# Query and key blocks of an attention layer: a block's weights split in every second step, from two buffers loaded a block ahead

## The chip, the core and the metric

The kernel runs on one core of a Trainium2 chip. Its engines each run a queue of their own in order and meet through semaphores: TensorE (PE: matmuls and transposes), VectorE (DVE), ScalarE (ACT), GpSimd (POOL) and SyncE (SP, which here issues DMA transfers). The metric is device time in microseconds of one execution. The profile is one execution taken by the hardware profiler; its times are counted from the first instruction of the span.

## The reference, cut to what matters

The input is 32 sequences of 32 tokens of 512 numbers (1024 tokens). A first layer (a per-sequence projection and a mixture of 16 experts) is added to it, giving x1. The second layer is attention over a paged cache, followed by a projection with low-rank experts. The part in question is the head of the second layer:

```python
q = einsum('bsd,ed->bse', x, Wq).reshape(bsz, seqlen, HQ, D)   # HQ = 32, D = 128
k = einsum('bsd,ed->bse', x, Wk).reshape(bsz, seqlen, HK, D)   # HK = 8
v = einsum('bsd,ed->bse', x, Wv).reshape(bsz, seqlen, HK, D)
q = _rope(_rmsnorm(q, q_norm_w), pos)
k = _rope(_rmsnorm(k, k_norm_w), pos)
```

`_rmsnorm` divides each head's 128 numbers by the root of their mean square and multiplies by a weight; `_rope` multiplies by cosines, and adds the swapped halves times sines.

## The kernel before

The kernel is written by hand, engine by engine; the order in each queue is the order of the program. Its stages are the first layer with its experts, the gathering of the routed rows into x1, the value projections, the query and key stage, the attention and the last projections.

The weights of the three projections are twelve blocks of 512 columns: two for values (blocks 0 and 1), eight for queries, two for keys. Tokens are eight tiles of 128 (`g`, G = 8), the contraction is four chunks of 128 (`k`, KC = 4). To keep the precision of float32, each operand is split into a high part (rounded to fp32r) and a low part (the rest), and a product is made of three matmuls (`project`, L1101): high by high, high by low, low by high, so twelve matmuls of 128x512 a tile. A block's weights are split chunk by chunk: ScalarE writes the high part (`split_hi`, L717), VectorE subtracts it from the raw block and writes the low part (`split_lo`, L1544). `w_hi` and `w_lo` have two slots, for the block in use and the next.

The query and key stage runs ten blocks `n` of eight tiles `g`; step `t = n * 8 + g`. In step t

- TensorE projects tile t + 3 (L1105 to L1107) into one of four PSUM banks, and then transposes tile t, four 128x128 transposes (L1129), after VectorE's sum of tile t;
- ScalarE takes the root of the mean squares of tile t + 1 (L780), copies the transposed tile t - 1 out to `stage` (L788), squares tile t + 3 with sums (four times L773), and then may make one `split_hi`;
- VectorE takes the reciprocal of the root (L1601), normalises tile t (L1603), adds the two products of tile t - 1 (`rotate_sum`, L1617), multiplies tile t by the cosines (`rotate_first`, L1611), and then may make one `split_lo`;
- GpSimd multiplies the swapped halves of tile t by the sines, in two instructions (L589, L591), once tile t is normalised;
- SyncE stores `stage` to `rope_dram`, in the last blocks fetches pages of the cache for the attention, and loads the raw weights of a coming block (`load_block`, L360).

In every block but the last, ScalarE splits one chunk of the next block in each of the steps g = 0 to 3, and VectorE in g = 1 to 4. There is one raw buffer, `wblk` (`wstage`): block n + 2 of the stage is loaded in step g = 4 of block n, when block n + 1 is split. The second value block has a raw buffer of its own, `v1_blk`, which is the memory of `q_all`; after its split this memory is free until the attention's first queries come into it, in the last block of the stage.

Of the kernel before, what the change touches and what calls it, by code (L numbers as in the profile page):

```python
# [39 lines left out]
G = T // P  # L40
BG = P // S
KC = H // P
# [10 lines left out]
NPP, PSIZE = 16, 32  # L53
# [4 lines left out]
NV_BLK = HK * D // H  # L58
NQ_BLK = HQ * D // H
# [22 lines left out]
DMA = 16  # L82


def build(nc, x, condition, page_table, seqlens, cond_w, gate_wt, gate_bias, experts, k_pages, v_pages, wqkv, wo,
# [3 lines left out]
    with ctx:  # L89
        def sb(name, shape, dt=F32):  # L90
            return ctx.enter_context(nc.sbuf_tensor(name, shape, dt))

        def sem(name):
            return ctx.enter_context(nc.semaphore(name))
# [110 lines left out]
        wblk = wstage[:, :].rearrange("p (k n) -> p k n", k=KC)  # L205
# [3 lines left out]
        query_lo = nc.alloc_sbuf_tensor_at("query_lo", [P, 2, NQ_BLK, P], F32R, offset=q_at)  # L209
        q_sb = [q_all[:, i * NQ_BLK * P:(i + 1) * NQ_BLK * P].rearrange("p (n t) -> p n t", n=NQ_BLK) for i in range(2)]  # L210
        v1_blk = q_all[:, :].rearrange("p (k n) -> p k n", k=KC)
        stage_at = nc.sbuf_base
        stage = sb("stage", [P, 2, 512])
        mask_all = sb("mask_all", [P, 2 * LK])
# [55 lines left out]
        x1t_done, x1t_ready, x1_stored = map(sem, ("x1t_done", "x1t_ready", "x1_stored"))  # L270
        norm_in, tab_ready, trig_arg, trig_done = map(sem, ("norm_in", "tab_ready", "trig_arg", "trig_done"))
        wblk_in, v1_in, whi_done, wsplit_done, xhi_done = map(sem, ("wblk_in", "v1_in", "whi_done", "wsplit_done", "xhi_done"))
        tile_hi_done, tile_split_done, xgt_hi_done = map(sem, ("tile_hi_done", "tile_split_done", "xgt_hi_done"))
        vproj_done, vstage_ready = sem("vproj_done"), sem("vstage_ready")
        vstored = [sem(f"vstored{s}") for s in range(2)]
# [31 lines left out]
        ROPE_BLK = NQ_BLK + NK_BLK  # L307
# [33 lines left out]
        def _(sp):  # L341
# [15 lines left out]
                sp.dma_start(wexp[:, e, :], experts[e + 1, :, :]).then_inc(wexp_in[e], DMA)  # L357


            def load_block(n, split=None):  # L360
                if split is not None:
                    sp.wait_ge(wsplit_done, split)
                sp.dma_start(wblk, wqkv[n, :, :, :] if isinstance(n, int) else
                             wqkv[bass.ds(n, 1), :, :, :].rearrange("o p k n -> (o p) k n")).then_inc(wblk_in, DMA)

            load_block(0)
            sp.wait_ge(weights_ready, 1)
# [17 lines left out]


            load_block(NV_BLK, KC)
            for g in range(G):
                for n in range(NV_BLK):
                    t = g * NV_BLK + n  # L390
                    sp.wait_ge(vstage_ready, t + 1)
                    sp.dma_start(vnew_dram[g * P:(g + 1) * P, n * 512:(n + 1) * 512], stage[:, n, :]).then_inc(vstored[n], DMA)
# [14 lines left out]
            def load_pages(slot, pages, first, last, last_value=NPP):  # L407
                load_keys(slot, pages, first, last)
                load_values(slot, pages, first, min(last, last_value))

            def page_numbers(b):
                at = ptab[0:1, b * NPP:(b + 1) * NPP] if isinstance(b, int) else ptab[0:1, bass.ds(b * NPP, NPP)]
                return nc.values_load_multi_w_load_instructions(at, engines=[mybir.EngineType.SP], min_val=0, max_val=63)[1]
# [1 line left out]

            sp.wait_ge(acc_done, ADDS)
            sp.dma_start(x1_dram.rearrange("(g p) n -> p g n", p=P), acc[:, :, :]).then_inc(x1_stored, DMA)
            load_block(NV_BLK + 1, (NV_BLK + 1) * KC)

            def load_new_values(b, slot):  # L420
                v = vnew_dram[b * S:(b + 1) * S, :] if isinstance(b, int) else vnew_dram[bass.ds(b * S, S), :]
# [2 lines left out]
            def load_new(b, slot):  # L424

                rope = rope_dram[b] if isinstance(b, int) else rope_dram[bass.ds(b, 1)].rearrange("o d n t -> (o d) n t")
                sp.dma_start(q_sb[slot][:, :, :], rope[:, 0:NQ_BLK, :]).then_inc(q_in[slot], DMA)
                sp.dma_start(k_sb[slot][:, NPP, :].rearrange("p (n t) -> p n t", n=NK_BLK), rope[:, NQ_BLK:ROPE_BLK, :])\
                    .then_inc(kq_in[slot], DMA)

            def store_rope(n, load=False, prefetch=None, new=False):

                if prefetch is not None:
                    slot, first, last = prefetch
                    pages = page_numbers(slot)
                for g in range(G):
                    sp.wait_ge(rstage_ready, n * G + (g + 1))
                    dst = (rope_dram[g * BG:(g + 1) * BG, :, n, :].rearrange("b d t -> d b t") if isinstance(n, int) else  # L440
                           rope_dram[g * BG:(g + 1) * BG, :, bass.ds(n, 1), :].rearrange("b d o t -> d b (o t)"))
                    sp.dma_start(dst,
                                 stage[:, g % 2, :].rearrange("p (b t) -> p b t", b=BG)).then_inc(rstored[g % 2], DMA)
                    if load and g == KC:
                        load_block(n + (NV_BLK + 2), n * KC + (NV_BLK + 2) * KC)
                    if prefetch is not None:
                        load_pages(slot, pages, first + (last - first) * g // G, first + (last - first) * (g + 1) // G,
                                   NPP - PPC if slot == 1 else NPP)
                    if new and g == 2:

                        sp.wait_ge(rstored[0], (n * (G // 2) + 1) * DMA)
                        for slot_new in range(2):
                            sp.wait_ge(vstored[slot_new], NV_BLK * G // 2 * DMA)
                        for slot_new in range(2):
                            load_new(slot_new, slot_new)
                            load_new_values(slot_new, slot_new)

            with sp.Fori(0, ROPE_BLK - 5) as n:
                store_rope(n, load=True)
            for n in range(ROPE_BLK - 5, ROPE_BLK - 1):  # L460
                slot, half = divmod(n - (ROPE_BLK - 5), 2)
                store_rope(n, n + 2 < ROPE_BLK, (slot, half * NPP // 2, (half + 1) * NPP // 2))
            store_rope(ROPE_BLK - 1, new=True)


# [182 lines left out]
        def _(act):  # L648
# [65 lines left out]
            def split_hi(k, slot, loaded=None, block=wblk):  # L714
                if loaded is not None:
                    act.wait_ge(*loaded)
                nc.scalar.activation(w_hi[slot][:, k, :], block[:, k, :], ACT.Copy).then_inc(whi_done, 1)  # L717
# [73 lines left out]

            act.wait_ge(pool_step, 2)

            def rope_block(n, other, first=False, final=False):

                for g in range(G):
                    t = n * G + g
                    if g < G - 1 or not final:
                        root(t + 1, (g + 1) % 2)
                    if g >= 1 or not first:  # L800
                        rope_out(t - 1, (g - 1) % 2, None if first and g < 3 else n * (G // 2) + (g - 1) // 2)
                    if g < G - 3 or not final:
                        square(t + 3, g + 3)
                    if g < KC and not final:
                        split_hi(g, other, (wblk_in, n * DMA + 3 * DMA) if g == 0 else None)

            for t in range(2):
                square(t, t, first=True)
            root(0, 0)
            square(2, 2)  # L810
            rope_block(0, 1, first=True)
            with act.Fori(0, (ROPE_BLK - 2) // 2) as h:
                rope_block(h * 2 + 1, 0)
                rope_block(h * 2 + 2, 1)
            rope_block(ROPE_BLK - 1, 0, final=True)
            rope_out(ROPE_BLK * G - 1, 1, ROPE_BLK * G // 2 - 1)


# [508 lines left out]
        def _(dve):  # L1327
# [91 lines left out]
            slot, tokens = by_group(rt_slot), rt_tokens  # L1419
# [122 lines left out]
            def split_lo(b, k, slot, block=wblk):  # L1542
                dve.wait_ge(whi_done, b * KC + (k + 1))
                nc.vector.tensor_tensor(w_lo[slot][:, k, :], block[:, k, :], w_hi[slot][:, k, :], ALU.subtract)\  # L1544
                    .then_inc(wsplit_done, 1)
# [37 lines left out]
            for n in range(G * TOPK):  # L1583
                g, k = divmod(n, TOPK)
# [6 lines left out]
            x_low(G - 1)  # L1591
            for k in range(KC):
                split_lo(NV_BLK, k, 0)


            heads = lambda a, slot: a[:, slot, :].rearrange("p (j d) -> p j d", j=REP)
# [19 lines left out]
                dve.wait_ge(rs_done, t + 1)  # L1616
                nc.vector.tensor_tensor(rc[:, slot, :], rc[:, slot, :], rs[:, slot, :], ALU.add).then_inc(rope_done, 1)  # L1617

            def rope_block(n, other, tab, first=False, final=False):

                for g in range(G):
                    t = n * G + g
                    normalise_heads(t, g)
                    if g >= 1 or not first:
                        rotate_sum(t - 1, (g - 1) % 2)
                    rotate_first(t, g, tab, first and g < 2)
                    if 1 <= g <= KC and not final:
                        split_lo(n + (NV_BLK + 1), g - 1, other)

            dve.wait_ge(tab_ready, 2)  # L1630
            rope_block(0, 1, 0, first=True)
# [1 line left out]
                rope_block(h * 2 + 1, 0, 0)  # L1633
                rope_block(h * 2 + 2, 1, 0)
            for n in range(NQ_BLK - 1, ROPE_BLK):
                rope_block(n, (n + 1) % 2, n // NQ_BLK, final=n + 1 == ROPE_BLK)
            rotate_sum(ROPE_BLK * G - 1, 1)


# [129 lines left out]
            for first in range(0, G, 3):  # L1769
                n = min(3, G - first)  # L1770
# [91 lines left out]
```

## Time and profile before

| | us |
|---|---|
| median of the three runs | 1605.63 |
| lowest and highest run | 1598.41, 1605.64 |
| the profiled execution, its own time | 1596.78 |
| its span, first to last instruction | 1594.3 |
| TensorE busy in the span | 1493.5 (94%) |
| VectorE busy | 1185.0 (74%) |
| ScalarE busy | 919.9 (58%) |
| GpSimd busy | 586.0 (37%) |

The busy share is an average over stages with different limits. A matmul is pipelined and its end is modelled, so TensorE can read as busy while its next instruction could have started earlier; the distance between starts of the same instruction in neighbouring steps is the surer reading. In the rows, an idle time in square brackets stands just before the instruction, with what ended it.

### The profile page before, as it was taken

How to read it: one execution, taken by the hardware profiler on the slowest of the kernel's cores; microseconds unless marked ns; L12 is line 12 of the kernel's file. 1: busy time of each engine (PE TensorE's matmuls, PEld its weight loads, DVE VectorE, ACT ScalarE, POOL GpSimd, SP SyncE). 2: the span in 40 equal slices, each digit the busy share in tenths (PEclk: the TensorE clock that was granted, in tenths of full speed). 3: DMA queues.
4: the chain of work that ended last, by engine and by line, in shares of the span. 5: the costliest groups of instructions: out<-in, count | busy, mean ns of one | idle time of the engine just before them, and what ended most of it. 6: DMA issues, size and time to landing. Idle time of an engine off the chain costs nothing.

```text
span 1594.3 us, 33021 instructions
## 1 busy us (share of the span) xinstructions
PE 1493.5 (94%) x9230; PEld 1268.2 (80%) x9231; DVE 1185.0 (74%) x2269; ACT 919.9 (58%) x2618; POOL 586.0 (37%) x537
## 2 busy tenths in 40 slices
PE   4999999995999999988999999999999999899898
PEld 3556666664777777767999999999999999788686
DVE  2667767776378888886888888888888888455663
ACT  2225556561366565556778787878787877223241
POOL 3012222215256666673444444444444442000200
PEclk9999999997999999997999999999999999999999
DMA  6414666326643436553888898888898895577531
GB/s 204 158 53 165 214 212 234 129 93 199 203 127 100 127 116 201 167 159 111 258 271 299 273 294 288 285 278 282 284 291 285 286 320 185 180 258 248 189 118 53
DMA packets 222402, 326.74 MB, mean 205 GB/s; under 512 B 22483, under 2 KB 162291, under 8 KB 218436
## 3 DMA queue, kind: packets, MB, share of 16 engines
q1 hardware_dynamic: 178196, 208.86, 41.0%
q0 software_dynamic: 24528, 84.78, 16.4%
q10 hardware_dynamic: 19552, 31.60, 5.4%
q8 instruction: 58, 0.95, 0.2%
q14 instruction: 68, 0.56, 0.1%
HBM read 266.57 MB, written 58.59 MB: 204 GB/s over the span
## 4 chain that ended last, share of the span: by engine, by line
PE 80%; DVE 5%; issue 4%; ACT 4%; DMA 4%; SPq 2%; POOL 1%; ACTq 1%; DVEq 0%; POOLq 0%
PE ps L1191 13%; PE ps L1177 7%; PE ps L1007 5%; PE ps L1105 4%; PE ps L1107 4%; PE ps L1106 4%; PE ps L1166 4%; PE ps L1164 4%; PE ps L1165 4%; PE ps L1193 3%; PE ps L1231 3%; PE ps L1232 3%; PE ps L1233 3%; PE ps L1031 3%; PE ps L1033 2%
## 5 line engine op out<-in xcount | busy, mean ns | idle before, releaser
L1191 PE MATMUL ps<-stage,cache 128*128 128x128 f32 x2048 | 270.3, 275 | 0.6 <-DVE ot_sb L1675 0.5
L1191 PEld LDWEIGHTS ps<-stage,cache 128*128 128x128 f32 x2048 | 250.9, 192 | 1.1 <-issue 1.0
L610 POOL DMA_INDIRECT cache<-in_v_pages,value_rows x120 | 134.7, 1123 | 232.4 <-PE ps L1193 203.1
L1661 DVE TENSOR_TENSOR key_lo<-cache,key_hi 128x544 fp32r<-128x544 f32 x256 | 203.0, 794 | 3.4 <-ACT key_hi L848 3.4
L822 ACT ACTIVATE p_all<-p_all,negmax 128x544 f32<-128x544 f32 x256 | 187.5, 733 | 3.3 <-DVE negmax L1647 3.3
L1647 DVE CUSTOM_DVE_ANT_0 p_all<-ps,mask_all 128x544 f32<-128x544 f32 x256 | 183.1, 716 | 3.5 <-POOL mask_all L629 2.1
L832 ACT ACTIVATE stage<-ps 128x256 f32<-128x256 f32 x256 | 98.4, 385 | 130.2 <-PE ps L1178 123.3
L1164 PE MATMUL ps<-key_hi,query_hi 128*128 128x288 f32 (+1 forms) x512 | 169.6, 331 | 3.3 <-DVE key_lo L1661 3.3
L1105 PE MATMUL ps<-w_hi,x_hi 128*128 128x512 f32 x384 | 158.7, 413 | 6.2 <-DVE x_lo L1578 5.2
L848 ACT ACTIVATE key_hi<-cache 128x544 fp32r<-128x544 f32 x256 | 163.7, 640 | 0.9 <-DMA cache<-in_k_pages 0.9
L1177 PE MATMUL ps<-ident,p_all 128*128 128x128 f32 x1024 | 155.4, 275 | 6.0 <-ACT p_all L822 6.0
L1504 DVE TENSOR_TENSOR w_lo<-cache,w_hi 128x1024 fp32r<-128x1024 f32 x94 | 114.6, 1220 | 58.9 <-ACT w_hi L683 57.1
L1671 DVE COPY stage<-ps 128x256 f32<-128x256 f32 x256 | 108.2, 423 | 63.8 <-PE ps L1178 63.6
L773 ACT ACTIVATE mask_all<-ps 128x128 f32<-128x128 f32 x320 | 84.3, 278 | 115.7 <-PE ps L1107 115.6
L1107 PE MATMUL ps<-w_hi,x_lo 128*128 128x512 f32 x384 | 151.0, 393 | 0.0
L1106 PE MATMUL ps<-w_lo,x_hi 128*128 128x512 f32 x384 | 149.9, 390 | 0.0
L1166 PE MATMUL ps<-key_lo,query_hi 128*128 128x288 f32 (+1 forms) x512 | 149.6, 292 | 0.0
L1165 PE MATMUL ps<-key_hi,query_lo 128*128 128x288 f32 (+1 forms) x512 | 148.2, 289 | 0.0
L589 POOL TENSOR_TENSOR p_all<-cache,ot_sb 128x256 f32<-128x256 f32 x80 | 88.0, 1099 | 126.7 <-DVE cache L1603 126.7
L1177 PEld LDWEIGHTS ps<-ident,p_all 128*128 128x128 f32 x1024 | 120.3, 142 | 8.8 <-ACT p_all L822 8.5
L683 ACT ACTIVATE w_hi<-cache 128x1024 fp32r x94 | 94.3, 1051 | 42.6 <-issue 36.1
L620 POOL TENSOR_TENSOR query_lo<-q_all,query_hi 128x512 fp32r<-128x512 f32 x64 | 82.8, 1294 | 91.2 <-ACT query_hi L839 91.1
(240 smaller groups left out, 3574.0 us busy)
## 6 DMA issues: line engine op xcount, KB each, us to landing
cache<-in_k_pages SPq DMA_DIRECT2D x512, 128.0 KB
cache<-in_experts SPq DMA_DIRECT2D x16, 1536.0 KB, 7.4
rope_dram<-stage SPq DMA_DIRECT2D x80, 256.0 KB, 2.5
q_all<-rope_dram SPq DMA_DIRECT2D x32, 512.0 KB, 4.0
arena<-o_dram SPq DMA_DIRECT2D x30, 448.0 KB, 3.9
arena<-inverse_dram SPq DMA_DIRECT2D x30, 448.0 KB, 4.8
routed_dram<-arena ACTq DMA_DIRECT2D x47, 256.0 KB, 2.0
wstage<-in_wqkv SPq DMA_DIRECT2D x11, 1024.0 KB, 5.6
```

The source lines that it names most:

```text
L822: nc.scalar.activation(p_sb[n % RING][:, :], p_sb[n % RING][:, :], ACT.Exp, bias=negmax[:, n % RING:n % RING + 1], scale=-1.0, accum_out=r ...
L848: nc.scalar.activation(key_hi[n % RING][:, :].rearrange("p (c k) -> p c k", k=PSIZE), k_sb[slot][:, :, hk * PSIZE:(hk + 1) * PSIZE], ACT.C ...
L1105: mm(bank(s), x_hi[:, k, group], w_hi[slot][:, k, :], start=k == 0, stop=False)
L1106: mm(bank(s), x_hi[:, k, group], w_lo[slot][:, k, :], start=False, stop=False)
L1107: last = mm(bank(s), x_lo[:, k, group], w_hi[slot][:, k, :], start=False, stop=k == KC - 1)
L1164: mm(to, q_hi, high, start=True, stop=False)
L1165: mm(to, q_lo, high, start=False, stop=False)
L1166: last = mm(to, q_hi, low, start=False, stop=True)
L1177: transpose(dst, p[:, c * P:(c + 1) * P], ident[:, :])
L1191: mm(bank(6)[:, 0:P], v_sb[slot][:, c, hk * D:(hk + 1) * D], pt_sb[n % 2][:, c * P:(c + 1) * P], start=c == 0, stop=False)
L1647: nc.vector.tensor_tensor_reduce(out=p_sb[n % RING][:, :], in0=ps[n % 2][:, FIRST:FIRST + LK], in1=mask[slot][:, :], scale=1.0, scalar=3.0 ...
L1661: nc.vector.tensor_tensor(key_lo[:, slot, :, keys], k_sb[slot][:, :, keys], key_hi[n % RING][:, :].rearrange("p (c k) -> p c k", k=PSIZE), ...
```

## The change

The raw weights get two buffers in turn, `wblk` for even and `v1_blk` for odd blocks of the stage, each with its own semaphore, and block n + 3 is loaded in step g = 4 of block n. Splits are made in even steps only. ScalarE makes chunks 2 and 3 of the next block in g = 0 and 2, and chunks 0 and 1 of the block after it in g = 4 and 6 (`w_hi` of the block in use may be overwritten from g = 4 on, as its last tile is then projected). VectorE makes chunks 1, 2 and 3 of the next block in g = 0, 2 and 4 and chunk 0 of the block after it in g = 6, so each low part follows its high part by two steps. Ahead of the stage ScalarE splits chunks 0 and 1, and VectorE chunk 0, of the stage's second block, which is now loaded before the value projections; the load waits until the second value block's low parts are done, which frees its buffer. TensorE's, GpSimd's and all other work is as before.

```diff
+        rope_blk = [wblk, v1_blk]
+        blk_in = [wblk_in, v1_in]
...
-            def load_block(n, split=None):
+            def load_block(n, split=None, buf=0):
                 if split is not None:
                     sp.wait_ge(wsplit_done, split)
-                sp.dma_start(wblk, wqkv[n, :, :, :] if isinstance(n, int) else
-                             wqkv[bass.ds(n, 1), :, :, :].rearrange("o p k n -> (o p) k n")).then_inc(wblk_in, DMA)
+                sp.dma_start(rope_blk[buf], wqkv[n, :, :, :] if isinstance(n, int) else
+                             wqkv[bass.ds(n, 1), :, :, :].rearrange("o p k n -> (o p) k n")).then_inc(blk_in[buf], DMA)
...
             load_block(NV_BLK, KC)
+            load_block(NV_BLK + 1, NV_BLK * KC, 1)
             for g in range(G):
...
-            load_block(NV_BLK + 1, (NV_BLK + 1) * KC)
+            load_block(NV_BLK + 2, (NV_BLK + 1) * KC)
...
-                    if load and g == KC:
-                        load_block(n + (NV_BLK + 2), n * KC + (NV_BLK + 2) * KC)
+                    if load is not None and g == KC:
+                        load_block(n + (NV_BLK + 3), n * KC + (NV_BLK + 2) * KC, load)
...
-            with sp.Fori(0, ROPE_BLK - 5) as n:
-                store_rope(n, load=True)
+            store_rope(0, load=1)
+            with sp.Fori(0, (ROPE_BLK - 6) // 2) as h:
+                store_rope(h * 2 + 1, load=0)
+                store_rope(h * 2 + 2, load=1)
...
-            def rope_block(n, other, first=False, final=False):
+            def rope_block(n, other, landed, first=False, final=False):
...
-                    if g < KC and not final:
-                        split_hi(g, other, (wblk_in, n * DMA + 3 * DMA) if g == 0 else None)
-
+                    if g in (0, 2) and not final:
+                        split_hi(g // 2 + 2, other, None, rope_blk[other])
+                    if g in (4, 6) and landed is not None:
+                        split_hi(g // 2 - 2, 1 - other, (blk_in[1 - other], landed) if g == 4 else None, rope_blk[1 - other])
+
+            for k in range(2):
+                split_hi(k, 1, (v1_in, 2 * DMA) if k == 0 else None, v1_blk)
             for t in range(2):
                 square(t, t, first=True)
...
             for k in range(KC):
                 split_lo(NV_BLK, k, 0)
+            split_lo(NV_BLK + 1, 0, 1, v1_blk)
...
-                    if 1 <= g <= KC and not final:
-                        split_lo(n + (NV_BLK + 1), g - 1, other)
+                    if g in (0, 2, 4) and not final:
+                        split_lo(n + (NV_BLK + 1), g // 2 + 1, other, rope_blk[other])
+                    if g == G - 2 and not last:
+                        split_lo(n + (NV_BLK + 2), 0, 1 - other, rope_blk[1 - other])
```

## Rows read from the trace of the kernel before

**Rows 1.** The page: the chain that ended last, shares of the span by engine.

```profile
PE 80%; DVE 5%; issue 4%; ACT 4%; DMA 4%; SPq 2%; POOL 1%; ACTq 1%; DVEq 0%; POOLq 0%
```

**Rows 2.** Three stretches: first block, next seven, ninth. Columns: us; busy us per engine.

```profile
446.01:473.55 27.54, 26.25 (x129) 20.68 (x129) 23.82 (x37) 15.12 (x76) 16.92 (x16) 1.00 0.35 107
473.55:670.10 196.55, 185.34 (x898) 144.66 (x897) 167.28 (x253) 116.32 (x588) 125.92 (x113) 1.00 0.48 143
670.10:698.14 28.04, 26.48 (x129) 20.69 (x129) 23.88 (x37) 16.61 (x84) 18.05 (x17) 1.00 0.49 136
```

**Rows 3.** TensorE in order of time, the fifth block's transposes and one projection's start.

```profile
557.75 0.65 PE L1129 MATMUL ps<-ident,p_all 128*128 128x128 f32 x4
561.87 0.66 PE L1129 MATMUL ps<-ident,p_all 128*128 128x128 f32 x4 [0.73 <-DVE p_all L1617]
...
569.27 0.66 PE L1129 MATMUL ps<-ident,p_all 128*128 128x128 f32 x4 [0.28 <-DVE p_all L1617]
569.68 0.47 PE L1105 MATMUL ps<-w_hi,x_hi 128*128 128x512 f32 x1
...
572.97 0.66 PE L1129 MATMUL ps<-ident,p_all 128*128 128x128 f32 x4 [0.28 <-DVE p_all L1617]
...
579.43 0.60 PE L1129 MATMUL ps<-ident,p_all 128*128 128x128 f32 x4
...
582.62 0.60 PE L1129 MATMUL ps<-ident,p_all 128*128 128x128 f32 x4
```

**Rows 4.** Groups of instructions by line, from 446.01 to 698.14 us.

```profile
L1129 PE MATMUL ps<-ident,p_all 128*128 128x128 f32 x288 | 45.5, 280 | 15.7 <-DVE p_all L1617 15.7
L1544 DVE TENSOR_TENSOR w_lo<-wstage,w_hi 128x512 fp32r<-128x512 f32 x36 | 30.7, 853 | 15.1 <-ACT w_hi L717 15.0
L717 ACT ACTIVATE w_hi<-wstage 128x512 fp32r<-128x512 f32 x36 | 23.3, 648 | 0.0
```

**Rows 5.** ScalarE in order of time: squares and root, with and without a split between.

```profile
569.03 0.28 ACT L773 ACTIVATE mask_all<-ps 128x128 f32<-128x128 f32 x1 [1.36 <-PE ps L1107]
...
570.57 0.31 ACT L780 ACTIVATE rms<-ssq,eps 128x4 f32<-128x4 f32 x1
...
572.73 0.28 ACT L773 ACTIVATE mask_all<-ps 128x128 f32<-128x128 f32 x1 [1.36 <-PE ps L1107]
...
573.75 0.32 ACT L780 ACTIVATE rms<-ssq,eps 128x4 f32<-128x4 f32 x1
```

**Rows 6.** VectorE and GpSimd in order of time, the same block.

```profile
560.32 0.17 DVE L1601 RECIPROCAL rinv<-rms 128x4 f32<-128x4 f32 x1
...
562.37 1.18 POOL L591 TENSOR_TENSOR p_all<-cache,ot_sb 128x256 f32<-128x256 f32 x1
...
562.96 1.15 DVE L1544 TENSOR_TENSOR w_lo<-wstage,w_hi 128x512 fp32r<-128x512 f32 x1
...
564.02 0.17 DVE L1601 RECIPROCAL rinv<-rms 128x4 f32<-128x4 f32 x1
...
571.42 0.17 DVE L1601 RECIPROCAL rinv<-rms 128x4 f32<-128x4 f32 x1
...
572.23 0.68 DVE L1617 TENSOR_TENSOR p_all<-p_all 128x512 f32<-128x512 f32 x1
...
574.09 0.18 DVE L1601 RECIPROCAL rinv<-rms 128x4 f32<-128x4 f32 x1
```

**Rows 7.** VectorE and ScalarE in order of time, ahead of the stage.

```profile
368.93 2.49 DVE L1544 TENSOR_TENSOR w_lo<-q_all,w_hi 128x512 fp32r<-128x512 f32 x4
...
436.30 0.28 ACT L773 ACTIVATE mask_all<-ps 128x128 f32<-128x128 f32 x1 [3.50 <-PE ps L1107]
...
441.82 0.18 DVE L1601 RECIPROCAL rinv<-rms 128x4 f32<-128x4 f32 x1 [8.68 <-ACT rms L780]
```

**Rows 8.** DMA issues by line: KB each, median us to landing.

```profile
wstage<-in_wqkv SPq DMA_DIRECT2D x11, 1024.0 KB, 5.6
```

**Rows 9.** One stretch of the gathers: columns as in rows 2, then clock, DMA share.

```profile
375.00:380.00 5.00, 1.11 (x4) 0.71 (x4) 2.90 (x4) 0.60 (x1) 3.78 (x5) 0.50 0.68 193
```

More of the change, by code:

```diff
@@ L429, in load_new, with store_rope @@
                     .then_inc(kq_in[slot], DMA)
-            def store_rope(n, load=False, prefetch=None, new=False):
+            def store_rope(n, load=None, prefetch=None, new=False):
                 if prefetch is not None:
@@ L456, in store_rope @@
                             load_new_values(slot_new, slot_new)
-            with sp.Fori(0, ROPE_BLK - 5) as n:
-                store_rope(n, load=True)
+            store_rope(0, load=1)
+            with sp.Fori(0, (ROPE_BLK - 6) // 2) as h:
+                store_rope(h * 2 + 1, load=0)
+                store_rope(h * 2 + 2, load=1)
             for n in range(ROPE_BLK - 5, ROPE_BLK - 1):
                 slot, half = divmod(n - (ROPE_BLK - 5), 2)
-                store_rope(n, n + 2 < ROPE_BLK, (slot, half * NPP // 2, (half + 1) * NPP // 2))
+                store_rope(n, (n + 1) % 2 if n + 3 < ROPE_BLK else None, (slot, half * NPP // 2, (half + 1) * NPP // 2))
             store_rope(ROPE_BLK - 1, new=True)
@@ L810, in _ @@
             square(2, 2)
[L811 to L815, printed above, removed]
+            rope_block(0, 1, 3 * DMA, first=True)
+            with act.Fori(0, NQ_BLK // 2 - 1) as h:
+                rope_block(h * 2 + 1, 0, h * DMA + 3 * DMA)
+                rope_block(h * 2 + 2, 1, h * DMA + 4 * DMA)
+            for n in range(NQ_BLK - 1, ROPE_BLK):
+                rope_block(n, (n + 1) % 2, (n // 2 + 3) * DMA if n + 2 < ROPE_BLK else None, final=n + 1 == ROPE_BLK)
             rope_out(ROPE_BLK * G - 1, 1, ROPE_BLK * G // 2 - 1)
@@ L1617, in rotate_sum, with rope_block @@
                 nc.vector.tensor_tensor(rc[:, slot, :], rc[:, slot, :], rs[:, slot, :], ALU.add).then_inc(rope_done, 1)
-            def rope_block(n, other, tab, first=False, final=False):
+            def rope_block(n, other, tab, first=False, last=False, final=False):
                 for g in range(G):
@@ L1635, in _ @@
             for n in range(NQ_BLK - 1, ROPE_BLK):
-                rope_block(n, (n + 1) % 2, n // NQ_BLK, final=n + 1 == ROPE_BLK)
+                rope_block(n, (n + 1) % 2, n // NQ_BLK, last=n + 2 >= ROPE_BLK, final=n + 1 == ROPE_BLK)
             rotate_sum(ROPE_BLK * G - 1, 1)
```

## Prediction

> **What bounds the kernel now.** I read four views in this order: the chain that ended last, to see which engine sets the time; the stretches of the query and key stage, to see how long a block takes; TensorE's order of time, to see where in a block its time goes; and the same steps on ScalarE, VectorE and GpSimd, to see who holds TensorE up. The chain is 80% TensorE [rows 1]. In the stage itself TensorE reads as busy for 26.5 of the 28.04 us of a block [rows 2], so at first sight there is little to win; but a matmul's end is modelled, and the distance between steps says more. A block has eight steps. On TensorE a step is a projection of one 128-token tile (twelve matmuls, for the tile three steps ahead) and four transposes of the current tile. In one block the transposes start at 557.75, 561.87, two steps on at 569.27, then at 572.97, two steps on at 579.43, then at 582.62 [rows 3]: distances of 4.12, three of 3.70, then 3.23 and 3.19. The long steps are the ones with weight splits in them, and ahead of their transposes TensorE waits for VectorE's sum, L1617 (15.7 us over the nine blocks as the waits are counted [rows 4]). Without waits a step takes 3.19 (579.43 to 582.62). Nine blocks take 27.54 + 196.55 + 28.04 = 252.13 us [rows 2]; 72 steps at 3.19 would take 229.7. So 22.4 us is all that placing the splits can win.
>
> **Why a split step is long.** Three engines work in a ring, each strictly in its own order. ScalarE squares a tile when its projection ends, then (in a split step) makes a high part, then takes the next root; VectorE takes the reciprocal of that root, multiplies, and only then adds the previous tile's rotated halves; TensorE transposes that sum and only then starts the next projection. The links, from [rows 3, 5, 6]: squares to root 1.02 us (572.73 to 573.75), or 1.54 with a high split between (569.03 to 570.57); root to reciprocal 0.34 (573.75 to 574.09); reciprocal to sum 0.81 (571.42 to 572.23); sum to transposes 0.74 (572.23 to 572.97); transposes to the next first matmul 0.41 (569.27 to 569.68); that matmul to the squares of its tile 3.05 (569.68 to 572.73). Squares of one tile thus lead, one turn of the ring later, to the squares of the tile two steps on: there are two rings, one for even and one for odd steps. A turn without a split is 1.02 + 0.34 + 0.81 + 0.74 + 0.41 + 3.05 = 6.37 us, just what TensorE itself needs for two steps (2 x 3.19 = 6.38). That the unsplit ring has no slack decides this case.
>
> In the long steps VectorE's low split stands in the ring too, as it waits for the high split made just before it: squares at 569.03, transposes at 572.97, so 3.94 + 0.41 + 3.05 = 7.40 us for two steps, the measured 3.70 each.
>
> **The change, part by part.**
>
> *High splits in even steps only.* Of the 36 inside the stage 34 stay; two go ahead of it. Each still stands between squares and root, and adds 0.52 (1.54 less 1.02) to its ring. All of them now fall into the even ring: 1.54 + 0.34 + 0.81 + 0.74 + 0.41 + 3.05 = 6.89 us per two steps, 3.445 a step. ScalarE idles 1.36 us a step [rows 5], but before the squares, not between them and the root, so that idle time hides nothing. In the old order the odd ring was held as well, but only for four steps of eight. Now the even ring is held in all eight.
>
> *Low splits in even steps, two steps behind their high split.* This removes the wait for ScalarE (15.0 us over 36 [rows 4]). What is left is the split's place on VectorE, straight behind the first rotation. The trace has just that case in the second long step of a block: nothing is named that the split at 562.96 waited for, yet the reciprocals on its two sides stand 3.70 apart (560.32 to 564.02), against 2.67 without a split (571.42 to 574.09) [rows 6]. It took 1.15 us, because GpSimd's second product was running from 562.37 for 1.18 us [rows 6], where a split costs 0.62 when four run in a row (2.49 us for four [rows 7]). I take 3.70. It delays the odd reciprocal, one step after the even ring's. The longest way through both: squares to even reciprocal 1.54 + 0.34 = 1.88, then 3.70 to the odd one, 0.81 + 0.74 = 1.55 to its transposes, 0.41, one plain TensorE step 3.19, and 3.05 to the next squares of the same parity: 13.78 us in four steps, again 3.445. With an unhindered split (2.67 + 0.62 = 3.29 from reciprocal to reciprocal) this way would be shorter, and the even ring would still give 3.445. So the even ring is the floor. I take 3.45 a step, distances alternating at about 3.24 and 3.65.
>
> *Three splits moved ahead of the stage.* Two high splits stand before the first squares, where ScalarE waits 3.50 us, and one low split before the first reciprocal, where VectorE waits 8.68 [rows 7]. They need 2 x 0.52 and 0.62, so I take nothing. Without that cover they would cost 1.7. The low split now in step 0 runs while GpSimd makes the first tile's products; it can cost from 0 to 0.6 (one unhindered split), and I take 0.3.
>
> *The block loaded earlier.* Blocks now come into two buffers, each some eight steps before its first split instead of four. ScalarE did not wait for a block before (no idle time ahead of L717 [rows 4]), and 5.6 us to landing [rows 8] leaves room in either order. SyncE's queue has as many loads, one of them further forward: the 1024 KB of the second block leave once the second value block's low splits are done, at 371.42 (368.93 + 2.49 [rows 7]). Queued behind that wait are the stores of the new values, which are not ready before the first projection. But the load then runs beside GpSimd's gathers of the routed rows, and there VectorE adds as each gather lands, while TensorE, busy 1.11 us of five, waits for the sums [rows 9]. The trace does not show such a load in this place. Bounds: 0, if the DMA engines have room beside the gathers, and 5.6, the load's whole time to landing [rows 8]. They are 68% busy there [rows 9], so a third of their time is free, and I take 1.0, near the lower end. The Trainium skill (DMA: Bandwidth & Descriptors, Issuing engines are not separate DMA queues) says that transfers started by different engines share the same 16 DMA engines and interleave. By that rule the gathers pay, up to the 5.6 us; no run here shows how much.
>
> **The sum.** First block: 8 x 3.45 = 27.60 against 27.54, +0.06. Seven blocks: 56 x 3.45 = 193.20 against 196.55, -3.35. Ninth block (splits up to its fifth step): 5 x 3.45 + 3 x 3.19 = 26.82 against 28.04, -1.22. Stage start +0.3, gathers +1.0. Together -3.2 us. The profiled execution took 1596.78 us (a span of 1594.3), which makes 1593.6. The median of the three runs shown, 1605.63, lies 0.55% above that execution; -0.20% of it gives **1602.4 us**.
>
> **Rivals.**
>
> *The splits find room and every step runs at 3.19.* Then -22.4 + 1.3 = -21.1 us, 1584.5. For it: VectorE alone would manage, as 3.70 + 2.67 = 6.37 for two steps. Against it: ScalarE takes the root after the split, so 0.52 has no place to go in a ring of 6.37. This needs the root not to wait for the split.
>
> *VectorE's split costs more than the row.* If a split straight behind the rotation were first held until GpSimd's second product ends (562.37 + 1.18 = 563.55) and then took its 1.15 us on top, the next reciprocal would come at 564.70, x = 4.38 us after the last. At x the stage runs at (10.08 + x)/4 = 3.615 a step, and over the 69 steps of the sum that is 69 x (3.615 - 3.45) = 11.4 us more: +8.2 us, 1613.9. It decides from x = 4.37 on. For it: all 35 low splits left in the stage now stand in that place. Against it: the row with just this order gives 3.70, once in each of nine blocks. The Trainium skill (SBUF — State Buffer, Who interferes with whom) says that a VectorE instruction with two SBUF inputs is held until a GpSimd instruction that reads SBUF has finished. By that rule the split waits for the second product and then runs at its own speed, and so costs what the row shows, not more.
>
> *The gathers pay the load in full.* +4.6 on my sum: +1.4 us, 1607; no measurable difference either.
>
> *The change does nothing here.* If the 7.40 ring had another cause than the split's wait, steps would stay at 3.50 on average: +1.3 us, 1607.
>
> **How the numbers follow.** About 0.5% (8 us) is what a measurement of this kernel can tell from no change; the runs shown spread by 7.2 us. Chances: my forecast 0.66, all splits hidden 0.08, slower VectorE 0.08, gathers in full 0.10, nothing 0.08. My case has its own width: 0.03 a step over 69 steps is 2.1 us, the gathers -1 to +4.6, and the runs' scatter reaches 7.2 below the median shown. The low end is 1591 (my case at its best and half the scatter more), the high end 1609 (gathers in full, with the step at its worst). That leaves the first two rivals outside. Faster by over 0.5%: 0.19 (the first rival, and scatter on a gain of 0.2%); within 0.5%: 0.68; slower: 0.13 (the second rival and scatter).
>
> **What would show each step.** The transposes should start at distances near 3.24 and 3.65 in turn through all split blocks, 27.6 us a block; TensorE's wait for L1617 falls to about half of 15.7, as only every second step is above 3.4. VectorE's low splits should all last near 1.15 with no wait for L717. Squares to root should stay at 1.54 in even steps, 1.02 in odd. The start of the first value projection shows what the gathers paid. Steps of 3.19 beside high splits would refute the ring; two reciprocals around a low split further apart than 3.70 would refute my price for VectorE.

## The result, and the profile after

Ten runs of each kernel, taken together: 1595.69 us after (1591.12 to 1599.31), 1603.11 before (1598.41 to 1606.77), ratio 0.9952 [0.9936, 0.9967]. In square brackets stands a ratio's 95% interval. Measured a second time, later: 1594.50 us, ratio 0.9977 [0.9960, 0.9993]; the unchanged kernel beside it gave 1.0010 [0.9993, 1.0027]. The change gains about a quarter of a per cent by the one and half a per cent by the other; the two intervals together reach from 0.07 to 0.64%. The forecast, 1602.4, was 6.7 us too high, inside its range and on the right side.

The profiled execution after took 1597.21 us, a span of 1595.5. That is 1.2 us *longer* than the span of before, although the medians say 7.4 shorter: two single executions can't be compared end to end at this size. What repeats is the stage. It moved from 252.13 us [rows 2] to 248.13, and in a second profile of each kernel from 252.49 to 247.88.

The three stretches of the stage after (first block, next seven, ninth; columns as in [rows 2]: us, then busy us of TensorE, its weight loads, VectorE, ScalarE, GpSimd, then clock, DMA share, GB/s):

```profile
444.04:471.69 27.65, 26.45 (x129) 20.68 (x129) 25.17 (x37) 15.26 (x78) 18.05 (x17) 1.00 0.37 113
471.69:665.58 193.89, 185.92 (x896) 144.12 (x897) 175.66 (x253) 116.18 (x591) 125.95 (x113) 1.00 0.48 140
665.58:692.17 26.59, 26.05 (x128) 20.77 (x129) 22.97 (x35) 15.25 (x81) 18.04 (x17) 1.00 0.53 138
```

The first block lost 0.11 us, the seven gained 2.66 and the ninth 1.45. TensorE's busy time in them stayed as it was (238.1 us before, 238.4 after); what fell is the time between its steps. Its transposes, in order of time in the middle of the stage (start, us, and in brackets the idle time before and what ended it):

```profile
558.01 0.61 PE L1139 MATMUL ps<-ident,p_all 128*128 128x128 f32 x4
561.67 0.66 PE L1139 MATMUL ps<-ident,p_all 128*128 128x128 f32 x4 [0.31 <-DVE p_all L1628]
564.93 0.60 PE L1139 MATMUL ps<-ident,p_all 128*128 128x128 f32 x4
568.53 0.66 PE L1139 MATMUL ps<-ident,p_all 128*128 128x128 f32 x4 [0.23 <-DVE p_all L1628]
571.79 0.64 PE L1139 MATMUL ps<-ident,p_all 128*128 128x128 f32 x4
```

Distances of 3.66, 3.26, 3.60, 3.26: a long and a short step in turn, where before one block held 4.12, three of 3.70 and then short ones [rows 3]. The step of 4.12 is gone, but so are most of the steps of 3.19. The groups of the stage by line (busy us, mean ns, idle before and what ended it):

```profile
L1139 PE MATMUL ps<-ident,p_all 128*128 128x128 f32 x288 | 45.5, 280 | 11.4 <-DVE p_all L1628 11.4
L1554 DVE TENSOR_TENSOR w_lo<-q_all,w_hi 128x512 fp32r<-128x512 f32 x18 | 22.0, 1224 | 0.0
L1554 DVE TENSOR_TENSOR w_lo<-wstage,w_hi 128x512 fp32r<-128x512 f32 x16 | 19.6, 1224 | 0.0
```

The low splits no longer wait for ScalarE (15.0 us in [rows 4], now nothing), but each takes 1.22 us instead of a mean of 0.85: VectorE's busy time went up by 8.4 us in the seven blocks. Why they are slow, and who still holds TensorE, stands in the order of time of ScalarE, VectorE and GpSimd over two steps:

```profile
568.34 0.28 ACT L778 ACTIVATE mask_all<-ps 128x128 f32<-128x128 f32 x1 [1.39 <-PE ps L1117]
569.35 0.65 ACT L722 ACTIVATE w_hi<-wstage 128x512 fp32r<-128x512 f32 x1
569.87 0.31 ACT L785 ACTIVATE rms<-ssq,eps 128x4 f32<-128x4 f32 x1
570.21 0.18 DVE L1612 RECIPROCAL rinv<-rms 128x4 f32<-128x4 f32 x1 [0.60 <-ACT rms L785]
571.03 0.68 DVE L1628 TENSOR_TENSOR p_all<-p_all 128x512 f32<-128x512 f32 x1
571.99 0.28 ACT L778 ACTIVATE mask_all<-ps 128x128 f32<-128x128 f32 x1 [1.32 <-PE ps L1117]
572.27 1.18 POOL L596 TENSOR_TENSOR p_all<-cache,ot_sb 128x256 f32<-128x256 f32 x1
572.78 1.22 DVE L1554 TENSOR_TENSOR w_lo<-wstage,w_hi 128x512 fp32r<-128x512 f32 x1
573.00 0.31 ACT L785 ACTIVATE rms<-ssq,eps 128x4 f32<-128x4 f32 x1
573.92 0.17 DVE L1612 RECIPROCAL rinv<-rms 128x4 f32<-128x4 f32 x1
```

Squares to root is 1.53 us with the high split between (568.34 to 569.87) and 1.01 without (571.99 to 573.00). In the even step VectorE waits 0.60 us for that root, while ScalarE had idled 1.39 us ahead of its squares: idle time on the wrong side of the link. Reciprocal to reciprocal around the low split is 3.71. The low split begins at 572.78, 0.67 us before GpSimd's product ends at 573.45, and ends 0.55 after it.

### The profile page after: what moved, and what is told of

Same layout as the page of the kernel before. It is cut to its first block, busy times and chain, and to the rows that moved or that the text cites. A ratio compares the mean times of both kernels' runs of the same rounds, so it can differ in the third digit from the quotient of the medians.

```text
span 1595.5 us, 32951 instructions
## 1 busy us (share of the span) xinstructions
PE 1493.3 (94%) x9230; PEld 1267.0 (79%) x9231; DVE 1195.7 (75%) x2269; ACT 918.8 (58%) x2618; POOL 586.6 (37%) x537
## 4 chain that ended last, share of the span: by engine, by line
PE 75%; DVE 7%; DMA 5%; issue 4%; ACT 4%; SPq 3%; POOL 1%; ACTq 1%; DVEq 0%; POOLq 0%
PE ps L1201 12%; PE ps L1187 6%; PE ps L1017 5%; PE ps L1176 4%; PE ps L1174 4%; PE ps L1175 3%; PE ps L1115 3%; PE ps L1117 3%; PE ps L1116 3%; PE ps L1203 3%; PE ps L1241 3%; PE ps L1243 3%; PE ps L1242 3%; PE ps L1041 2%; PE ps L1043 2%
## 5 line engine op out<-in xcount | busy, mean ns | idle before, releaser
L1115 PE MATMUL ps<-w_hi,x_hi 128*128 128x512 f32 x384 | 158.6, 413 | 4.9 <-DVE x_lo L1588 3.9
L1116 PE MATMUL ps<-w_lo,x_hi 128*128 128x512 f32 x384 | 150.0, 391 | 0.0
```

The costliest lines, as they stand in the source:

```text
L1115: mm(bank(s), x_hi[:, k, group], w_hi[slot][:, k, :], start=k == 0, stop=False)
L1116: mm(bank(s), x_hi[:, k, group], w_lo[slot][:, k, :], start=False, stop=False)
```

## The experiments

My theory: the high split, standing between squares and root, sets the pace of the even ring, 3.445 us a step; VectorE's low split holds only the odd steps. The first rival is that VectorE, dearer by its slow low splits, sets the pace. The second question is what the load beside the gathers and the start of the stage cost. In the edits shown, `...` marks lines left out.

**No low splits in the stage.**

```diff
-split_lo(n + (NV_BLK + 1), g // 2 + 1, other, rope_blk[other])
+dve.wait_ge(whi_done, (n + (NV_BLK + 1)) * KC + (g // 2 + 2))
+dve.sem_inc(wsplit_done, 1)
...
```

> This kernel is the changed one with the 35 low splits inside the query and key stage left out (VectorE only counts them done), so the low parts of those blocks are stale. Ring theory (the high split between squares and root sets the pace of every second step, 6.89 us per two steps): nothing changes, distances still 3.24 and 3.65 in turn, the stage from its first to its 73rd transposes stays at 247 to 248 us (248.13 in the changed kernel, 252.13 before). VectorE theory (the low split behind the first rotation, 3.70 between reciprocals, sets the pace): the distances fall to 3.19, the stage to about 230, some 18 us less.

Stage 247.38 us, against 248.13; total 1596.12, ratio to before 0.9972 [0.9956, 0.9988]. TensorE's transposes of this kernel, in order of time:

```profile
553.56 0.66 PE L1139 MATMUL ps<-ident,p_all 128*128 128x128 f32 x4 [0.29 <-DVE p_all L1628]
556.82 0.60 PE L1139 MATMUL ps<-ident,p_all 128*128 128x128 f32 x4
560.53 0.66 PE L1139 MATMUL ps<-ident,p_all 128*128 128x128 f32 x4 [0.37 <-DVE p_all L1628]
563.79 0.60 PE L1139 MATMUL ps<-ident,p_all 128*128 128x128 f32 x4
567.43 0.66 PE L1139 MATMUL ps<-ident,p_all 128*128 128x128 f32 x4 [0.29 <-DVE p_all L1628]
```

The pattern stays: 3.26, 3.71, 3.26, 3.64. Thirty-five instructions of 1.22 us, 43 us of VectorE's work, were worth 0.75 us of the stage, and nothing in its seven middle blocks (193.89 us after), where VectorE's busy time fell from 175.66 to 146.22 us:

```profile
473.77:667.73 193.96, 185.41 (x897) 145.81 (x896) 146.22 (x225) 116.16 (x589) 126.40 (x113) 1.00 0.47 140
```

So VectorE's low splits are not what sets the pace here: the ring with the high split keeps it without them. That does not make them free. The prediction gave VectorE's way through both rings the same length, 13.78 us in four steps, and of two ways of equal length taking away one shows nothing. The bracket still names VectorE's sum, as it did before: in this kernel it is the last messenger of the ring, not its cause.

**No high splits in the stage.**

```diff
-split_hi(g // 2 + 2, other, None, rope_blk[other])
+act.sem_inc(whi_done, 1)
...
```

> This kernel is the changed one with the 34 high splits inside the stage left out (ScalarE only counts them done), so the high parts of those blocks are stale; the low splits stay. Ring theory: the ring of the even steps falls to 6.37 us; what is left is the way through one low split in four steps, 1.02 + 0.34 + 3.70 + 1.55 + 0.41 + 3.19 + 3.05 = 13.26 us, 3.315 a step: one long step of about 3.65 in four, the others 3.19 to 3.25, the stage at 238, 10 us less than in the changed kernel. VectorE theory: nothing changes, 248.

Stage 238.91 us, 9.22 less than after; total 1586.38, ratio 0.9925 [0.9903, 0.9947]. Its transposes:

```profile
553.20 0.60 PE L1141 MATMUL ps<-ident,p_all 128*128 128x128 f32 x4
556.47 0.66 PE L1141 MATMUL ps<-ident,p_all 128*128 128x128 f32 x4
559.72 0.60 PE L1141 MATMUL ps<-ident,p_all 128*128 128x128 f32 x4
563.19 0.66 PE L1141 MATMUL ps<-ident,p_all 128*128 128x128 f32 x4
566.45 0.60 PE L1141 MATMUL ps<-ident,p_all 128*128 128x128 f32 x4
```

3.27, 3.25, 3.47, 3.26: 13.25 us in four steps. The high splits, with 22 us of work, were worth 9.2; ScalarE is the engine that was idle 40% of the stage. What is left above 3.19 fits VectorE's way through both rings: the prediction's 13.78 for four steps without its 0.52 is 13.26, and VectorE is busy for 223.9 of the 238.9 us. The length agrees in every block (26.6 us, the ninth 26.1). The spread that I had expected, one long step in four, stands in the first block (3.25, 3.22, 3.18, 3.63); further on the long step shrinks, to 3.40 in the seventh block, and its neighbours grow by as much.

**The same high splits, made one step later and ahead of the squares.** No work is left out.

```diff
+if g in (1, 3) and not final:
+    split_hi(g // 2 + 2, other, None, rope_blk[other])
...
 square(t + 3, g + 3)
-if g in (0, 2) and not final:
-    split_hi(g // 2 + 2, other, None, rope_blk[other])
...
```

> The changed kernel with all its work, but ScalarE makes each high split one step later and ahead of that step's squares instead of behind the squares: in the time in which it waits for the projection to end. Ring theory: the same as with the high splits left out, one long step in four, the stage at 238, the whole kernel 10 us (0.6%) faster than the changed one. VectorE theory: 248, no change. A theory that ScalarE is short of time as such: no change either, since it does as much work in each two steps.

Stage 238.87 us, total 1589.23, ratio 0.9934 [0.9914, 0.9955]. ScalarE and TensorE of this kernel in order of time:

```profile
557.86 0.66 ACT L722 ACTIVATE w_hi<-q_all 128x512 fp32r<-128x512 f32 x1
559.55 0.28 ACT L778 ACTIVATE mask_all<-ps 128x128 f32<-128x128 f32 x1 [1.03 <-PE ps L1117]
560.57 0.31 ACT L785 ACTIVATE rms<-ssq,eps 128x4 f32<-128x4 f32 x1
```

The split now lies in the idle time ahead of the squares, of which 1.03 us is still left, and squares to root is 1.02 (559.55 to 560.57). The stage is as long as with no high splits at all (238.91): outside the link they cost nothing. The low splits now follow their high part by one step instead of two.

**The root taken straight behind its own tile's squares**, two steps earlier, so that the split stands behind the root.

```diff
-if g < G - 1 or not final:
-    root(t + 1, (g + 1) % 2)
...
 square(t + 3, g + 3)
+root(t + 3, (g + 3) % 2)
...
```

> The changed kernel with all its work and the splits where the change puts them, but ScalarE takes the root of a tile straight behind that tile's squares and not behind the next tile's squares. Ring theory: the ring then runs over three steps instead of two, 6.89 us against the 9.57 that TensorE needs for three, so a split is hidden by more than 2.6 us; VectorE alone needs 3.70 + 2.67 = 6.37 for two steps, just under TensorE's 6.38. All steps at 3.19 to 3.25, the stage at 230 to 233, the whole kernel 15 to 18 us (about 1%) faster than the changed one. VectorE theory: the low split still sets the pace, 248, no change.

Stage 230.40 us, total 1576.55, ratio 0.9863 [0.9843, 0.9883], the fastest version here. TensorE, and the other three engines around one split step:

```profile
550.23 0.60 PE L1137 MATMUL ps<-ident,p_all 128*128 128x128 f32 x4
553.44 0.60 PE L1137 MATMUL ps<-ident,p_all 128*128 128x128 f32 x4
556.63 0.60 PE L1137 MATMUL ps<-ident,p_all 128*128 128x128 f32 x4
559.84 0.60 PE L1137 MATMUL ps<-ident,p_all 128*128 128x128 f32 x4
...
557.68 1.19 POOL L596 TENSOR_TENSOR p_all<-cache,ot_sb 128x256 f32<-128x256 f32 x1
558.00 0.30 ACT L785 ACTIVATE rms<-ssq,eps 128x4 f32<-128x4 f32 x1
558.21 0.62 ACT L722 ACTIVATE w_hi<-wstage 128x512 fp32r<-128x512 f32 x1
558.86 0.69 DVE L1552 TENSOR_TENSOR w_lo<-wstage,w_hi 128x512 fp32r<-128x512 f32 x1 [0.59 <-ACT w_hi L722]
```

Every step takes 3.19 to 3.21, the short step of [rows 3], and no idle time stands before the transposes. All splits are in, so the rival "every step at 3.19" had the right price and the right condition: the root must not wait for the split. Freed of the ring, VectorE runs ahead until it waits 0.59 us for a high split, which costs nothing. That low split begins as GpSimd's product ends (558.87), and takes 0.69 us instead of 1.22 (the low splits of this stage have means of 0.77 and 0.81 us, one for each buffer).

**The early root in the old order**, the kernel before with that edit alone.

> The kernel before with its four splits in a row and one raw buffer, but with the root of a tile taken straight behind that tile's squares, ahead of the high split. Ring theory: here the low split waits for the high split made behind the squares just before it, so VectorE's reciprocal still stands behind the squares of the newest tile: the split steps keep 3.70 or a little more, the stage stays at 252 to 256, no gain. The lag of two steps between a high split and its low split, which the change brings, is then what makes the early root worth its 18 us. Rival: the root's place alone is the trouble, the old order of splits is as good as the new: the stage falls to 230 to 233.

Slower by 0.43%: total 1605.67, ratio to before 1.0043 [1.0027, 1.0060], stage 257.84, somewhat more than I had expected. Its split steps:

```profile
564.32 0.62 ACT L717 ACTIVATE w_hi<-wstage 128x512 fp32r<-128x512 f32 x1
564.97 0.69 DVE L1542 TENSOR_TENSOR w_lo<-wstage,w_hi 128x512 fp32r<-128x512 f32 x1 [3.86 <-ACT w_hi L717]
565.58 0.17 DVE L1599 RECIPROCAL rinv<-rms 128x4 f32<-128x4 f32 x1
567.13 0.66 PE L1127 MATMUL ps<-ident,p_all 128*128 128x128 f32 x4 [1.12 <-DVE p_all L1615]
```

VectorE, which could now run ahead, stops 3.86 us at the low split until the high split just made is there, and the next reciprocal is queued behind it. Over the stage the low splits wait 42.4 us for high parts, against 15.0 before [rows 4]:

```profile
L1542 DVE TENSOR_TENSOR w_lo<-wstage,w_hi 128x512 fp32r<-128x512 f32 x36 | 29.8, 827 | 42.4 <-ACT w_hi L717 42.4
```

The early root thus pays with the change and not without it. The wait points at the lag, two steps between a high part and its low part, which the change brought; that splits stand in even steps only came with it, and no run separates the two.

**The second block's load behind the seventh of the sixteen stores of new values** instead of beside the gathers.

```diff
-load_block(NV_BLK + 1, NV_BLK * KC, 1)
...
+if t == 6:
+    load_block(NV_BLK + 1, NV_BLK * KC, 1)
```

> The changed kernel with the 1024 KB load of the stage's second block issued after the seventh store of new values, when the gathers that TensorE waits for have landed. If the load costs the gathers time that the kernel pays (1.0 us in the sum), the first value projection starts earlier by that, counted from the last matmul of the experts (20.42 us in the changed kernel, 20.29 before). If the gathers make it up, that distance stays at 20.3 and only TensorE's first wait, for the first four rows, falls from 13.5 to the 12.0 of the kernel before.

Total 1597.11, ratio to before 0.9993 [0.9975, 1.0011], stage 248.07. The gathers' wait of TensorE first, in order of time: before (L1098, L1105), after (L1108, L1115), and with the late load (L1109, L1116).

```profile
374.93 0.75 DVE L1587 SCALAR_TENSOR_TENSOR acc<-cache,weight_k,acc 128x512 f32<-128x512 f32 x1 [0.60 <-DMA cache<-routed_dram,slot_u]
377.23 1.11 PE L1098 MATMUL ps<-ident,acc 128*128 128x128 f32 x4 [11.98 <-DVE acc L1587]
383.56 0.77 PE L1105 MATMUL ps<-w_hi,x_hi 128*128 128x512 f32 x1 [5.22 <-DVE x_lo L1578]
```

```profile
375.00 3.14 DVE L1597 SCALAR_TENSOR_TENSOR acc<-cache,weight_k,acc 128x512 f32<-128x512 f32 x4 [2.56 <-DMA cache<-routed_dram,slot_u]
376.67 1.11 PE L1108 MATMUL ps<-ident,acc 128*128 128x128 f32 x4 [13.45 <-DVE acc L1597]
381.66 0.77 PE L1115 MATMUL ps<-w_hi,x_hi 128*128 128x512 f32 x1 [3.88 <-DVE x_lo L1588]
```

```profile
376.32 1.11 PE L1109 MATMUL ps<-ident,acc 128*128 128x128 f32 x4 [12.09 <-DVE acc L1598]
382.42 0.77 PE L1116 MATMUL ps<-w_hi,x_hi 128*128 128x512 f32 x1 [4.98 <-DVE x_lo L1589]
419.15 1.13 ACT L764 ACTIVATE stage<-ps 128x512 f32<-128x512 f32 x2 [6.35 <-DMA vnew_dram<-stage]
419.80 0.50 PE L1116 MATMUL ps<-w_hi,x_hi 128*128 128x512 f32 x1 [1.75 <-ACT stage L764]
```

The load does delay the gathers: the first wait is 13.45 with it, 11.98 and 12.09 without. But the second wait is 3.88 instead of 5.22 and 4.98. The four other kernels that load beside the gathers have first waits of 13.42 to 13.76 us. From the start of the last matmul of the experts to the first value projection it is 20.29 and 20.19 us before, 20.42 and 19.91 after, 20.17 with the late load, and 19.87 to 20.21 in those four: no cost that can be told from scatter.

In its place the late load met the stores of the new values: TensorE waited 1.75 us at 419.80 for ScalarE's copy, and that copy 6.35 us for the store that holds its buffer. From the first value projection to the stage it took 65.66 us, against 62.38 and 63.86 in the two profiles after. These two differ with TensorE's granted clock, whose mean over the first 7 us of the stretch was 0.79 and 0.56 (1.00 is 2.4 GHz, 0.50 is 1.2). Before shows the same: 62.45 us at 0.78, 63.49 at 0.61. With the late load it was 0.60 and TensorE was busy for 61.19 us, in the second profile after for 61.15; so of the 1.80 us between these two the wait is nearly all. That is one profile of the late load, and that the load held up the store is argued, not shown.

The two repeats had these expectations:

> The changed kernel as it is, timed again. If only the stage changed (4.00 us shorter in its trace), the ratio is near 0.9975, and the first measurement (0.9952, a gain of 7.4 us) was partly scatter of the runs. If something outside the stage also became shorter, the ratio is again near 0.995.

> The kernel before as it is, as a new kernel against itself: ratio 1.000, and its own trace. If the parts outside the stage (experts, attention, last projections) scatter from execution to execution, they differ by several us from the first trace of the same kernel, while the stage repeats to 0.3 us (252.13).

Their times stand in the section on the result. Their stages, 247.88 and 252.49 us, show how well the stage repeats.

## Why the prediction was right in the mechanism and off in the size

*The ring and the high split: right.* 0.52 us of price (1.53 against 1.01), from the second block on steps of 3.24 to 3.29 and of 3.60 to 3.73 in turn, the 69 steps at a mean of 3.46 where I said 3.45. The blocks: 27.65, 193.89 and 26.59 against 27.60, 193.20 and 26.82. The stage gained 4.00 us, in the second pair of profiles 4.61, of the 4.51 forecast. That the even ring holds the pace by itself is shown by the kernel without low splits, which keeps the pattern; that VectorE's way is 0.52 shorter once the high split is out of the link agrees with the stage of the two kernels behind it.

*VectorE's low split: right, with a small miss.* 3.71 from reciprocal to reciprocal (I took 3.70), no wait for the high split, 1.22 us instead of 1.15. The rival that made it dearer falls. Its threshold was too generous: by the prediction's own sum any distance above 3.72 would have set the pace (10.08 + 3.72 is four times 3.45), and 4.37 is only where the loss passes 8 us. The runs add 1.22 us where a product ends 0.67 us after the split's begin, and 0.69 where it ends at the split's begin. The rule named there, from the Trainium skill (SBUF — State Buffer, Who interferes with whom), fits both.

*TensorE's wait for the sum: wrong.* I said half of 15.7; it is 11.4. I counted long steps and forgot what the rows show of each: about 0.28 us a long step, four long steps in a block as before, and of the waits only the long one of 0.73 [rows 3] gone.

*Three splits ahead of the stage and the start: nothing where I had 0 and +0.3.* From the first value projection to the first transposes of the stage: 62.45 before and 62.38 after, in the second profiles 63.49 and 63.86.

*The gathers: nothing where I had +1.0.* This is the mis-sized term. The gathers are delayed, and I priced the delay as lost. The rows show how it is made up: in before VectorE's sums stand 0.5 to 0.8 us apart, each waiting for a gather; in after four late gathers are added in one run of 3.14 us, and the next tile is on time. By the rule of the Trainium skill that the prediction cites (DMA: Bandwidth & Descriptors, Issuing engines are not separate DMA queues) the gathers pay; they do, by 1.47 us at the first tile, up to the point at which VectorE catches up.

*The sum.* With the measured terms of the first pair of profiles: -4.0 +0 +0 = -4.0 us instead of -3.2. The rest of the miss is the base: I scaled from the median of three runs, 1605.63, and ten gave 1603.11. 1603.1 less 4.0 is 1599.1, and 1595.69 was measured. These last 3.4 us are not explained. The second measurement's interval, 0.07 to 0.40%, holds the stage's 0.25%; the first, 0.33 to 0.64%, does not. Nor does another kernel repeat the surplus: worked out from their ratios, those with no low splits, no high splits, high splits first and the early root gain about 4.5, 12.0, 10.6 and 21.9 us over before, where their stages are 4.8, 13.2, 13.3 and 21.7 us shorter. That speaks for scatter in the first measurement. Parts that the change does not touch move by several us from profile to profile: the last matmul of the experts began at 363.27 in before and at 361.24 after. From the attention's first scores to the second half of the output projections behind it, it was 646.6 and 647.7 us in the two profiles of before, 651.3 and 645.7 in those of after. The long one has a row of its own on the page of after, ScalarE's wait for pages of the cache in the attention:

```profile
L858 ACT ACTIVATE key_hi<-cache 128x544 fp32r<-128x544 f32 x256 | 163.7, 640 | 5.7 <-DMA cache<-in_k_pages 5.7
```

It was 0.9 us in the profile of before, and nothing in the second profile after. A gain of the change outside the stage is not shown.

*The rival "nothing"* falls with the new pattern of steps; *"gathers in full"* with the distances above.

## What to carry to other kernels

Where engines pass a tile around in a ring, the price of an extra instruction is set by the link it stands in, not by its engine's busy share: 22 us of ScalarE's work cost 9.2 between squares and root and nothing ahead of the next squares, while 43 us of VectorE's work cost 0.75. Such a price holds only for the ring as it stands: with the high splits out of the link the stage stayed at 238.9 us, 8.5 above the 230.4 of the early root, and what held it there fits the way through those same low splits. So draw the ring with its links, find which have no slack, and move work out of them before spreading it evenly. A root taken two steps early was worth 17.7 us of stage here with no work saved, on top of the change, which sets the low parts two steps behind their high parts; on the kernel before, the same edit made it slower.

## What the runs showed that I had not expected

A megabyte loaded beside the gathers delayed the first rows by 1.47 us and the whole by nothing measurable, as VectorE had idle time between gathers in which to catch up. The same load behind the stores of new values, a place that looked emptier, coincided with a wait of 6.35 us for a store. And an edit that frees an engine to run ahead can cost time: with the early root in the old order, VectorE ran only as far as its next wait, 3.86 us, with the reciprocals queued behind it (257.84 us of stage against 252.13).
